# Mixture-of-experts stage: index tiles filled by VectorE from a list packed by turn, one loop on GpSimd

## The edit

`slots`, the list of row numbers, was laid out with 18 columns for each expert; now two columns follow each other for every granule in the order of the turns, with each expert's copy placed at a column read from `gran0`. VectorE fills `get_at` and `put_at` from it. GpSimd makes no copies and has one loop over all granules, in which a turn gathers granule g+1 and scatters granule g. The first scatter of zeros moves from `route` to `experts`.

```diff
 def keep_list(e, par):
+    first = dve.value_load(gran0[0:1, bass.ds(e, 1)], min_val=0, max_val=MAXG)
     dve.wait_ge(s_lf, e + 1)
-    nc.vector.tensor_copy(codes[:, bass.ds(e * SLOTS, SLOTS)], bank[2 + par][:, 0:SLOTS]).then_inc(s_lev, 1)
+    dve.wait_ge(s_lev, e + 1)
+    nc.vector.tensor_copy(codes[:, bass.ds(first * 2, SLOTS)], bank[2 + par][:, 0:SLOTS]).then_inc(s_lev, 1)
...
 # GpSimd
-def turn(n, new_rows):
-    pool.wait_ge(s_used, n + 1)
-    pool.wait_ge(s_xf, n + 1)
-    done = n * 5
-    if new_rows is not None:
-        done = done + 1
-        copy_rows(get_at[:, :], new_rows, done)
-    stand()
-    get()
-    put_tile(0, n, done + 1)
-    pool.wait_ge(s_put[1], n * 16 + 16)
-    copy_rows(put_at[1][:, :], last_at[:, 1:2], done + 2)
-    copy_rows(last_at[:, :], kept_at[:, :], done + 3)
-    copy_rows(kept_at[:, :], get_at[:, :], done + 4)
-    pool.wait_ge(s_ev[1], n + 1)
-    stand()
-    put_part(pool, d, 1, part, put_at, s_put)
-over_granules(pool, lambda par, e, g, j: turn(g, slots[:, bass.ds(e * SLOTS + j * 2, 2)]))
...
+def get(n):
+    pool.wait_ge(s_idx, n)
+    pool.wait_ge(s_xf, n)
+    pool.wait_ge(s_used, n)
+    pool.sem_inc(s_pool_turn, 1)
     for i in range(2):
         pool.indirect_dma_start(xrow[i][:, :], None, d["xrow"][:, :],
                                 bass.IndirectOffsetOnAxis(ap=get_at[:, i:i + 1], axis=0)).then_inc(s_get, 16)
+def put(i, g):
+    pool.wait_ge(s_ev[i], g + 2)
+    pool.sem_inc(s_pool_turn, 1)
+    pool.indirect_dma_start(d["y"][i][:, :], bass.IndirectOffsetOnAxis(ap=put_at[i][:, :], axis=0),
+                            part[i][:, :], None, compute_op=ALU.add).then_inc(s_put[i], 16)
...
+with pool.Fori(0, total) as g:
+    get(g + 2)
+    put(0, g)
+    put(1, g)
...
 # VectorE
+def choose(n):
+    nc.vector.tensor_copy(get_at[:, :], slots[:, bass.ds((n - 1) * 2, 2)]).then_inc(s_idx, 1)
 def evacuate(i, g):
     dve.wait_ge(s_l2[i], g + 2)
-    dve.wait_ge(s_put[i], g * 16 + 48)
+    dve.wait_ge(s_put[i], g * 16 + 16)
+    nc.vector.tensor_copy(put_at[i][:, :], slots[:, bass.ds(g * 2 + i, 1)])
     nc.vector.tensor_scalar(part[i][:, :], ops[i][:, 0:D], weight[:, i:i + 1], 1.0 / WSCALE,
                             ALU.mult, ALU.mult).then_inc(s_ev[i], 1)
...
     evacuate(0, g)
     take_weights(g + 2)
+    choose(g + 3)
     if split:
         split_low(1 - par, e + 2, (1,))
     evacuate(1, g)
```

More of the change, by code:

```diff
@@ L36 @@
 SG = P // B
+MAXG = N * KG * KE // GRAN + GE
+LIST = 2 * (MAXG + 2 * SPAN) + SLOTS
 def build(nc, io):
@@ L54, in build @@
         h = sb("h", [P, NT, D])
-        slots = sb("slots", [P, GE * SLOTS], I32)
+        slots = sb("slots", [P, LIST], I32)
         n_gran = sb("n_gran", [1, GE], I32)
@@ L64, in build @@
                sb("raw2", [P, KM * D])]
-        part = [sb(f"part{i}", [P, D]) for i in range(2)]
-        put_at = [sb(f"put_at{i}", [P, 1], I32) for i in range(2)]
         s_raw = [ctx.enter_context(nc.semaphore(f"raw_weights{i}_in")) for i in range(3)]
-        s_put = [ctx.enter_context(nc.semaphore(f"part{i}_added")) for i in range(2)]
-        early = raw, part, put_at, s_raw, s_put
+        early = raw, s_raw
         route(nc, io, ident, h, d, slots, tables, early)
@@ L538, in load_raw @@
         sp.dma_start(raw[2][:, :], io["W2"][bass.ds(e, 1), :, :].rearrange("o p n -> (o p) n")).then_inc(s_raw[2], 16)
-def put_part(pool, d, i, part, put_at, s_put):
-    pool.indirect_dma_start(d["y"][i][:, :], bass.IndirectOffsetOnAxis(ap=put_at[i][:, :], axis=0),
-                            part[i][:, :], None, compute_op=ALU.add).then_inc(s_put[i], 16)
 def route(nc, io, ident, h, d, slots, tables, early):
     n_gran, gran0, spans = tables
-    raw, part, put_at, s_raw, s_put = early
+    raw, s_raw = early
     ctx = ExitStack()
@@ L604, in route @@
         rhs_e = sb("rhs_e", [P, 2, NT, SLOTS], F16)
-        codes = sb("codes", [P, GE * SLOTS])
-        pos_code = sb("pos_code", [P, GE * SLOTS])
+        codes = sb("codes", [P, LIST])
+        pos_code = sb("pos_code", [P, LIST])
         pad_row = sb("pad_row", [P, 1])
-        empty = sb("empty", [P, GE * SLOTS])
+        empty = sb("empty", [P, LIST])
         tot = sb("tot", [1, GE])
@@ L629, in route @@
         s_ct, s_ctev, s_b2f, s_b2ev = sem("combT_full"), sem("combT_copied"), sem("b2_full"), sem("b2_added")
-        s_first = sem("first_parts_set")
         s_comb, s_mf = sem("weights_ready"), sem("mask_and_code_spread")
@@ L674, in _ @@
             nc.gpsimd.tensor_tensor(h[:], h[:], hb[:], ALU.add).then_inc(s_b2ev, 1)
[L676 to L684, removed]
         @block.scalar
@@ L916, in keep_list @@
             def keep_list(e, par):
+                first = dve.value_load(gran0[0:1, bass.ds(e, 1)], min_val=0, max_val=MAXG)
                 dve.wait_ge(s_lf, e + 1)
-                nc.vector.tensor_copy(codes[:, bass.ds(e * SLOTS, SLOTS)], bank[2 + par][:, 0:SLOTS]).then_inc(s_lev, 1)
+                dve.wait_ge(s_lev, e + 1)
+                nc.vector.tensor_copy(codes[:, bass.ds(first * 2, SLOTS)], bank[2 + par][:, 0:SLOTS]).then_inc(s_lev, 1)
+            nc.vector.memset(codes[:, :], 0.0).then_inc(s_lev, 1)
             for par in range(2):
@@ L927, in _ @@
                 keep_list(GE - 2 + par, par)
-            dve.wait_ge(s_lev, GE)
+            dve.wait_ge(s_lev, GE + 1)
             nc.vector.tensor_scalar(pos_code[:, :], codes[:, :], 0.0, None, ALU.is_gt)
@@ L968, in experts @@
         wall = sb("wall", [P, 2, GE])
+        part = [sb(f"part{i}", [P, D]) for i in range(2)]
         get_at = sb("get_at", [P, 2], I32)
-        kept_at = sb("kept_at", [P, 2], I32)
-        last_at = sb("last_at", [P, 2], I32)
+        put_at = [sb(f"put_at{i}", [P, 1], I32) for i in range(2)]
         ysum = [sb(f"ysum{i}", [P, NT, D]) for i in range(2)]
@@ L978, in experts @@
         s_bias = [sem("b1_rows_in0"), sem("b1_rows_in1")]
-        s_w3, s_xtb, s_set = sem("bias_pads_zeroed"), sem("ones_rows_set"), sem("first_rows_set")
+        s_w3, s_xtb, s_set = sem("bias_pads_zeroed"), sem("ones_rows_set"), sem("first_parts_set")
+        s_put = [sem(f"part{i}_added") for i in range(2)]
         s_wh, s_wl = sem("weights_high"), sem("weights_low")
-        s_idx, s_get = sem("indices_copied"), sem("rows_gathered")
+        s_idx, s_get = sem("rows_chosen"), sem("rows_gathered")
         s_unit, s_table = sem("unit_set"), sem("gelu_table_in")
@@ L1011, in over_granules @@
                                 body(par, e0 + par, first + j, j)
-        MAXG = N * KG * KE // GRAN + GE
         @block.sync
@@ L1038, in _ @@
             for i in range(2):
-                sp.wait_ge(s_put[i], total * 16 + 48)
+                sp.wait_ge(s_put[i], total * 16 + 16)
                 for k, (t0, t1) in enumerate(OUT_TILES):
@@ L1048, in _ @@
         def _(pool):
[L1049 to L1053, removed]
+            def get(n):
+                pool.wait_ge(s_idx, n)
+                pool.wait_ge(s_xf, n)
+                pool.wait_ge(s_used, n)
                 pool.sem_inc(s_pool_turn, 1)
-            def get():
                 for i in range(2):
@@ L1061, in get @@
                                             bass.IndirectOffsetOnAxis(ap=get_at[:, i:i + 1], axis=0)).then_inc(s_get, 16)
-            def copy_rows(dst, src, count):
-                stand()
[L1066 to L1072, removed]
-                stand()
-                put_part(pool, d, i, part, put_at, s_put)
@@ L1095, in _ @@
-            over_granules(pool, lambda par, e, g, j: turn(g, slots[:, bass.ds(e * SLOTS + j * 2, 2)]))
-            total = pool.value_load(gran0[0:1, GE:GE + 1], min_val=GE, max_val=MAXG)
[L1097 to L1101, removed]
+            def put(i, g):
[3 more added lines that the diff above has]
+                                        part[i][:, :], None, compute_op=ALU.add).then_inc(s_put[i], 16)
@@ new lines, in _ @@
+            for i in range(2):
+                nc.gpsimd.memset(part[i][:, :], 0.0).then_inc(s_set, 1)
+                nc.gpsimd.iota(put_at[i][:, :], [[0, 1]], base=N, channel_multiplier=1).then_inc(s_set, 1)
+            get(1)
+            pool.wait_ge(s_set, 4)
+            for i in range(2):
+                pool.indirect_dma_start(d["y"][i][:, :], bass.IndirectOffsetOnAxis(ap=put_at[i][:, :], axis=0),
+                                        part[i][:, :], None, compute_op=ALU.add).then_inc(s_put[i], 16)
@@ L1103, in _ @@
+            total = pool.value_load(gran0[0:1, GE:GE + 1], min_val=GE, max_val=MAXG)
+            with pool.Fori(0, total) as g:
+                get(g + 2)
+                put(0, g)
+                put(1, g)
+            pool.wait_ge(s_pool_turn, total * 3 + 1)
         @block.tensor
@@ L1141, in granule @@
                 layer1(par, 1)
-                pe.wait_ge(s_ev[0], g + 2)
+                pe.wait_ge(s_ev[0], g + 1)
                 layer2(par, 0, g, e)
                 transpose_x(g + 2)
-                pe.wait_ge(s_ev[1], g + 2)
```

(7 more changed lines are left out.)

## The program it belongs to

```python
glog = xf @ Wg + bg;  ggates, gidx = _topk_gates(glog, 2)            # 4 groups, 2 kept
elog = einsum('nd,gde->nge', xf, We) + be;  egates, eidx = _topk_gates(elog, 4)
combine = gw[:, :, None] * ew                                       # weight of a token for an expert
for g in range(G):
    h = gelu(einsum('nd,edm->enm', xf, W1[g]) + b1[g][:, None, :])    # 192 -> 768
    o = einsum('enm,emd->end', h, W2[g]) + b2[g][:, None, :]          # 768 -> 192
    y = y + einsum('end,ne->nd', o, combine[:, g, :])
h = h + y
```

## Baseline

| what | before |
|---|---|
| time, median of 3 runs (lowest to highest) | 1454.65 us (1452.02 to 1455.02) |
| span of the profiled execution | 1453.6 us |
| TensorE matmul busy | 1024.8 us, 70% |
| VectorE busy | 728.2 us, 50% |
| ScalarE busy | 690.4 us, 47% |
| GpSimd busy | 655.2 us, 45% |
| indirect gathers, GpSimd issue | 195.8 us, 174 of 1125 ns |
| indirect scatters into ya, GpSimd issue | 160.5 us, 89 of 1803 ns |
| indirect scatters into yb, GpSimd issue | 143.1 us, 89 of 1608 ns |

### One profiled run, no edit

One profiled execution on the slowest core, in us unless ns is written; L12 is line 12 of the kernel. 1 busy time (PEld: TensorE's weight loads), 2 busy tenths in 40 slices (PEclk: granted clock), 3 DMA queues, 4 the chain that ended last, 5 costly groups with the idle time before them and its releaser, 6 DMA issues.

```text
span 1453.6 us, 38403 instructions
## 1 busy us (share of the span) xinstructions
PE 1024.8 (70%) x13505; PEld 942.3 (65%) x13506; DVE 728.2 (50%) x1468; ACT 690.4 (47%) x1434; POOL 655.2 (45%) x846
## 2 busy tenths in 40 slices
PE   6149999996711665868777778777877777777762
PEld 5048888885601555767767767767866776766762
DVE  2545665664699884344443343434344335454542
ACT  0665555553210335455545445444455445565651
POOL 2000011012000306666666666666666666666663
PEclk9569999999555557999999999998999998899997
DMA  9300000002210104343433233325233325464655
GB/s 231 111 1 6 7 6 7 7 6 75 98 54 0 52 0 118 79 118 65 95 82 79 44 82 79 81 45 114 47 82 87 70 42 147 104 162 101 162 135 161
DMA packets 69017, 110.51 MB, mean 76 GB/s; under 512 B 10243, under 2 KB 47141, under 8 KB 68358
## 3 DMA queue, kind: packets, MB, share of 16 engines
q0 software_dynamic: 34368, 38.26, 16.5%
q1 hardware_dynamic: 34630, 72.00, 16.0%
HBM read 82.01 MB, written 28.21 MB: 76 GB/s over the span
## 4 chain that ended last, share of the span: by engine, by line
issue 20%; POOL 19%; DMA 17%; POOLq 4%; DVE 2%; DVEq 0%; PE 0%
DMA ya_d<-part,put_at 16%; POOL xg L1060 9%; POOL ya_d L543 4%; POOL put_at L1066 3%; POOL get_at L1066 2%; DVE wall L1229 2%; POOLq L1056 1%; POOL yb_d L543 1%; POOLq L1066 1%; POOLq L1067 1%; POOLq L1005 1%; DMA xg<-xrow_d,get_at 0%; POOLq L998 0%; DMA ysum<-yb_d 0%; POOL kept_at L1066 0%
## 5 line engine op out<-in xcount | busy, mean ns | idle before, releaser
L1133 PE MATMUL ops<-w2h,hidh 128*128 128x192 f16 x1032 | 277.0, 268 | 156.5 <-DVE hidl L1249 156.2
L1123 PE MATMUL hps<-xT,w1h 128*128 128x128 f16 x2064 | 290.6, 222 | 24.5 <-DVE w1lb L1222 18.5
L1235 DVE TENSOR_SCALAR part<-ops,weight 128x192 f32<-128x192 f32 x172 | 71.9, 418 | 463.0 <-DMA ya_d<-part,put_at 266.7
L1133 PE MATMUL ops<-w2h,hidl 128*128 128x192 f16 x1032 | 276.6, 268 | 0.0
L1133 PE MATMUL ops<-w2l,hidh 128*128 128x192 f16 x1032 | 276.4, 268 | 0.0
L1060 POOL DMA_INDIRECT xg<-xrow_d,get_at x174 | 195.8, 1125 | 101.7 <-POOL get_at L1066 72.1
L1123 PE MATMUL hps<-xTb,w1lb 97*128 97x128 f16 x1032 | 231.9, 225 | 0.0
L1123 PE MATMUL hps<-xT,w1hr 128*128 128x128 f16 x1032 | 229.1, 222 | 0.0
L1123 PE MATMUL hps<-xT,w1l 128*128 128x128 f16 x1032 | 228.8, 222 | 0.0
L1197 ACT ACTIVATE hidh<-hps 128x512 f16<-128x512 f32 x344 | 169.9, 494 | 115.9 <-PE hps L1123 109.3
L1133 PEld LDWEIGHTS ops<-w2h,hidh 128*128 128x128 f16 x1032 | 110.1, 107 | 171.4 <-DVE hidl L1249 169.8
(11 more groups left out here) (207 smaller groups left out, 2199.9 us busy)
## 6 DMA issues: line engine op xcount, KB each, us to landing
raw<-in_W SPq DMA_DIRECT2D x33, 576.0 KB, 3.7
raw<-in_W SPq DMA_DIRECT2D x33, 384.0 KB, 3.1
raw1r<-in_W SPq DMA_DIRECT2D x66, 192.0 KB
xp<-in_xpT SPq DMA_DIRECT2D x9, 384.0 KB, 8.4
xg<-xrow_d,get_at POOLq DMA_INDIRECT x174
xrow_d<-xrow SPq DMA_DIRECT2D x1, 1904.0 KB, 6.0
yb_d<-zeros SPq DMA_DIRECT2D x1, 1728.0 KB, 9.5
attn_d<-ao SPq DMA_DIRECT2D x32, 51.0 KB
```

The lines of the kernel that those rows point to most:

```text
L1123: mm = nc.tensor.matmul(o, w, x, start=(k == 0), stop=(k == len(terms) - 1))
L1133: mm = nc.tensor.matmul(ops[i][:, 0:D], a[i][:, col], w[par][:, wcol], start=(c == 0 and a is hidh and w is w2h), stop=(c == KM - 1 and a ...
L1235: nc.vector.tensor_scalar(part[i][:, :], ops[i][:, 0:D], weight[:, i:i + 1], 1.0 / WSCALE, ALU.mult, ALU.mult).then_inc(s_ev[i], 1)
```

## Timing with the edit

Slower: a run takes 2.7% more time than it did.

| what | before | after |
|---|---|---|
| time, median (lowest to highest) | 1454.84 us (1452.02 to 1456.53, 4 runs) | 1496.65 us (1487.36 to 1512.13, 4 runs) |
| median without the disturbed run | 1454.84 us (4 runs) | 1493.36 us (3 runs) |
| ratio | | 1.0267, 95% interval 1.023 to 1.0305 |
| profiled execution: time / span | span 1453.6 us | 1499.94 us / span 1498.1 us |

The kernel became 2.7% slower. The time lies outside the predicted range of 1380 to 1470 us and on the other side.

What follows compares the result with a forecast made beforehand. A ring through GpSimd was taken as the bound. Turns of 9.7 us over 86 granules gave 834 against 887 us; the 53 saved, discounted to 40, less 12 for loads, net 28: 1426 us, 8 in 10 between 1380 and 1470.

Steps and rivals of the forecast that it cites:

- layer 2 of the second tile: TensorE's layer-2 products in the changed kernel's expert turn, priced at 1.7 us from one stretch of the kernel before (1029.87 to 1031.56).
- a ring through GpSimd and the landing of the scatter into ya: Expert stage before: VectorE waits for the previous scatter's landing, behind gathers; scatter 41.2% of waits, gathers and copies 19%.
- a new ring through the gathers and layer 2: Expert stage after: next gather behind second scatter, behind second evacuation, behind layer 2, behind transposes of gathered rows; 9.5 us.
- Its length, 9.5 us: Changed expert turn: estimated sum of scatter issue, gather issues, landing, transposes, layer 2, evacuation and GpSimd wake-up; taken as 9.7.
- Turns that split weights should gain most: Expert turns in which VectorE splits weights: largest gain claimed, since VectorE no longer waits for a landing; no size given.
- Register loads in the list stage, 12 us: List stage: 32 added register loads on VectorE, at most 0.5 us each, counted as a loss of some 12 us.
- The way to the other side: Expert stage: gathers right behind a scatter land a microsecond later, ring 10.5 us, kernel about 1480 us; slower given 0.25.

## Looking back

### Why the prediction was wrong

The forecast was 1426 us, between 1380 and 1470, the outcome 1496.65. The mechanism was named in it, and one term, layer 2 of the second tile, was priced at a clock that the mechanism itself takes away: 1.7 us, where it took 2.17 in the mean.

**The main cause.** With the scatter in its own turn, GpSimd's program order ties the next granule's gathers to the second scatter, that one to the evacuation of tile 1, that to layer 2 of tile 1, and that to the rows gathered last. This ring, a chain of waits that closes once per turn, held the mean turn at 10.87 us. Shown by cutting it in two ways: with only the gathers moved between the two scatters the kernel took 1290.28 us, and with only the scatters put back by one turn 1356.59 us.

**Why slower and not only less fast.** In the ring TensorE waits 2.9 us for rows in the mean turn (251.7 us in 86). Behind many of these waits the granted clock falls (it was 0.50 from 1013.1 to 1016.9 us), and layer 2, which is next in the ring, takes 2.10 to 2.89 us in 46 of 82 turns, where it takes 1.50 in the others. With that wait filled by matmuls whose results nobody reads, the ring left whole, the clock of the stage rose from 0.90 to 1.00 and the time fell to 1436.81 us, 1.3% under the kernel before. The lost clock is thus worth 57 us, and without it the change would have been a small gain. In the chain of the profiled executions, whose expert stages differ by 63.9 us, 52 us of this are layer 2 and 10 us the transposes ahead of it; all other pieces together changed by 1.4 us.

Step by step:

- *What bounds the kernel before: a ring through GpSimd and the landing of the scatter into ya.* Right. With the own-turn scatter undone but GpSimd's copies still away, the landing of the scatter into ya is again the largest part of the chain (51.0% from 1000 to 1040 us) and the kernel takes 1356.59 us, so taking the copies off GpSimd, with the packed list and the single loop, was worth 98 us.
- *The change makes a new ring through the gathers and layer 2.* Right; the landing of the gathers (28.7%) and layer 2 (24.6%) lead the chain of the kernel after from 1000 to 1040 us.
- *Its length, 9.5 us.* This is the step that failed, by its layer-2 term above all. Its terms (us) stand here beside one turn with the wait filled and one of the kernel after, and beside the means of 82 turns of each:

| piece | predicted | one turn, clock 1.00 | one turn, clock down | mean, wait filled | mean, kernel after |
|---|---|---|---|---|---|
| second scatter issued, gap | 1.9 | 1.90 | 1.89 | 2.05 | 2.01 |
| first gather issued, gap | 1.3 | 1.32 | 1.75 | 1.36 | 1.38 |
| rows land | 2.8 | 2.82 | 3.18 | 2.95 | 2.98 |
| transposes, with the 0.05 ahead | 0.5 | 0.56 | 0.56 | 0.55 | 0.69 |
| layer 2, tile 1 | 1.7 | 1.50 | 2.62 | 1.51 | 2.17 |
| index copy and evacuation | 0.6 | 0.62 | 0.62 | 0.62 | 0.62 |
| GpSimd wakes up | 0.7 | 0.89 | 0.89 | 0.94 | 0.94 |
| sum | 9.5 | 9.6 | 11.5 | 10.0 | 10.8 |

  Of the 1.3 us by which the mean ring is longer than predicted, layer 2 is the largest part (0.47) and the transposes, slowed with it, 0.19. The rest is spread: GpSimd's wake-up 0.24, the issues 0.19, the landing 0.18. With the clock held up the mean was still 0.5 us above the sum, and the 9.6 of the single turn is a turn without delays. The layer-2 term came from a stretch of the kernel before (1029.87 to 1031.56) ahead of which TensorE had waited 1.56 us and in which the granted clock was still 1.00, and it was carried into a ring in which TensorE waits 2.9 us in the mean turn. Turns of the kernel after whose layer 2 took 1.50 us lasted 9.88 us in the mean, the others 11.48 (36 and 46 turns).

  The trace of the kernel before had this too. Two of its stretches, a wait of TensorE for rows and what follows it:

```profile
1012.20:1014.50 2.30, 0.17 (x3) 0.00 (x0) 0.00 (x0) 0.00 (x0) 1.88 (x4) 1.00 0.72 215
1014.50:1016.80 2.30, 2.21 (x23) 2.14 (x24) 0.80 (x3) 1.06 (x2) 1.55 (x1) 0.79 0.22 30
```

  There the slower products cost nothing, because they were not in the chain. The change put them into it.
- *Turns that split weights should gain most, as VectorE no longer waits for a landing.* Wrong. They went from 10.67 us to 11.14 in the mean, the others from 9.95 to 10.60; with the wait filled they take 10.50 and 9.78, and both kinds gain the same 0.17 us on the kernel before. VectorE now waits for rows and for layer 2 instead.
- *Register loads in the list stage, 12 us.* They cost nothing visible: the list was converted by 542.06 us, against 542.75 before. That the kernel with the wait filled came within 11 us of the forecast of 1426 is in part luck, since these 12 us made up for a ring that was set too short even at full clock.
- *The way to the other side: rows land a microsecond later, ring 10.5 us, 1480 us.* The size was near by luck, the cause was another. The rows landed 2.98 us after the second gather's issue began in the mean, 0.2 later than the 2.8 of the sum, and no later than with the wait filled (2.95); layer 2 took 1.0 us more than its 1.7 in the turns in which it was slow (mean 2.69).

The Trainium skill, "DMA: Bandwidth & Descriptors", section "Anatomy of one DMA — SWDGE (gpsimd) path", gives about 2.0 us plus bytes / 436e3 for a DMA from GpSimd; for the 114.7 KB of one gather that would be an estimated 2.3 us, and the trace's mean of 2.98 us from the start of the issue, behind another gather, is more.

### What to carry to other kernels

When work moves off an in-order queue, follow what now stands behind what: an issue that waits for its own turn's result holds back everything behind it, here the next turn's input, and moving that input ahead of the wait was worth 203 us with the same instructions. Price a ring's TensorE pieces at the clock that the ring itself leaves, and read that clock from many stretches behind waits, not from one, since waits of like length left either clock here. When an engine grows 127 us less busy and the time rises, look for the new wait in its idle time, not in its busy time.

### What the runs showed of the hardware

Adding work to TensorE shortened the kernel: 24 more matmuls per turn, placed in a wait, took 57 us off, because the granted clock stayed at 1.00. The length of one wait did not tell which clock followed: in the kernel after TensorE had waited 2.42 to 3.63 us ahead of the 36 layer 2s that took 1.50 us, and 1.94 to 4.05 us ahead of the 46 that took 2.10 to 2.89 us, with a median of 2.7 us in both groups. Three runs of the kernel after took 1487.36, 1493.36 and 1499.94 us at mean granted clocks of 0.853, 0.851 and 0.844, while those with the wait filled took 1436 to 1439 us; that the clock's coming and going makes that spread is likely and not shown.
